# Output projection and feed-forward of a decoder layer joined into one unrolled stage

### Which function is being tuned?

```python
def xattn(...):
    ...
    out = jnp.transpose(out, (0, 2, 1, 3)).reshape(B, N, C)
    return out @ Wp + bp

def _quantize(w):
    gamma = jnp.mean(jnp.abs(w))
    return jnp.clip(jnp.round(w / (gamma + EPS)), -1.0, 1.0)

def _bitlinear(x, w):
    return jnp.matmul(x, _quantize(w).T)

def ffn(x, w1, w2, w3):                 # 512 -> 1408, twice; 1408 -> 512
    x1 = _bitlinear(x, w1)
    x2 = _bitlinear(x, w2)
    hidden = jax.nn.sigmoid(x1) * x2
    return _bitlinear(hidden, w3)

...
x = _layernorm(x + xattn(x, ctx_2048, ...))
x = _layernorm(x + ffn(x, w1, w2, w3))
```

### Which lines change?

The two functions become one, `finish_rows`, in which every chunk is written out and no engine loops. The residual rows come in four loads, with the load of w2 between them, and GpSimd adds the bias to them ahead of the projection. The first layer norm is computed per pair of tiles, right behind the pair's second tile, with the inverse root by a bit trick and three Newton steps on VectorE (`spread`) instead of ScalarE's square root. The first pair is turned and split during the projection, and every later pair inside the chunk before its own: `turn_rows` behind blocks 3 and 6, the fp16 part (`high`) on ScalarE a block later, the `remainder` on VectorE and ScalarE two blocks later. ScalarE's sums of the weights begin at tiles 0, 5 and 12, VectorE's ternary pieces at slots 4, 9 and 16, ScalarE's scaled copies at slots 5, 10 and 17; slots from 14 on are the hidden blocks of chunk 0. The last layer norm is computed per pair too, behind block 8 of the next chunk, and a tile is stored when it is normalised. In the order of the instructions, `prepare` stands behind the copy of a turned tile on ScalarE, and the norm of a pair ahead of the ternary piece on VectorE.

Old lines in long runs are left out; they stand in the listing above.

```diff
-        s = {n: sem("s_" + n) for n in "raw raw1 x t tT o y var sqrt n xt xh xr xl mass total tern low chain".split()}
-
-
-        WEIGH, TERNARY, SCALE = (None, 2, 6), (1, 6, 10), (3, 8, 12)
+        ps_1, ps_2 = pb("ps_1", [P, 2, 512]), pb("ps_2", [P, 2, 512])
+        names = ("raw1 raw2 yb t tT o y1 n1 xt xh xr xl mass total tern low u sig hid hh left hl od y2 n2 out chain").split()
+        s = {n: sem("s_" + n) for n in names}
+        YCUTS = (0, 3, 6, 10, RT)
+        s_x = [sem(f"s_x{i}") for i in range(len(YCUTS) - 1)]
+
+        WEIGH, TERNARY, LOWER = (0, 5, 12), (4, 9, 16), (5, 10, 17)
+        TURN0, TURN1 = 3, 6
+        LAST = 2
+        ROWS_AT, LN_AT = (5, 7), 8
...
+            def rows_in(i):
+                at = slice(YCUTS[i], YCUTS[i + 1])
+                sp.dma_start(y[:, at, :], x1_dram.rearrange("(t p) d -> p t d", p=P)[:, at, :]).then_inc(s_x[i], 16)
+
+            rows_in(0)
+            rows_in(1)
             sp.dma_start(raw1[:].rearrange("p (c n) -> p c n", c=DC), weight_sources(a)[1]).then_inc(s["raw1"], 16)
+            rows_in(2)
+            rows_in(3)
             sp.wait_ge(s["mass"], PC)
             sp.wait_ge(s["tern"], PC)
             w = weight_sources(a)[2]
-            sp.dma_start(raw[2][:].rearrange("p (c n) -> p c n", c=w.shape[1]), w).then_inc(s["raw"], 16)
+            sp.dma_start(raw0[:].rearrange("p (c n) -> p c n", c=w.shape[1]), w).then_inc(s["raw2"], 16)
+            for t in range(RT):
+                sp.wait_ge(s["n2"], t + 1)
+                sp.dma_start(out[t * P:(t + 1) * P, :], y[:, t, :]).then_inc(s["out"], 16)
...
-            for i in range(3):
+            def sum_up(i):
                 pool.wait_ge(s["mass"], PC * (i + 1))
                 at = slice(PC * i, PC * (i + 1))
                 pool.partition_all_reduce(total[:, at], mass[:, at], P, bass.bass_isa.ReduceOp.add)\
                     .then_inc(s["total"], 1)
 
+            pool.wait_ge(s_in, 16 * len(loads))
+            for t in range(RT):
+                for i in range(len(YCUTS) - 1):
+                    if t == YCUTS[i]:
+                        pool.wait_ge(s_x[i], 16)
+                pool.tensor_tensor(y[:, t, :], y[:, t, :], bp[:], ALU.add).then_inc(s["yb"], 1)
+                if t == 5:
+                    sum_up(0)
+            sum_up(1)
+            sum_up(2)
...
+            def turn_out(t):
+
+                later(pe, s["tT"], t)
+                for c in range(DC):
+                    ins = pe.transpose(ps_t[:, 0, c, :], xo[:, t, c * P:(c + 1) * P], ident[:])
+                ins.then_inc(s["t"], 1)
+
+            def project(t):
+
+                pe.wait_ge(s["tT"], t + 1)
+                later(pe, s["y1"], t - 1)
+                for c in range(DC):
+                    ins = pe.matmul(ps_o[:, t % 2, :], yT[:, t % 2, c, :], wp[:, c, :], start=(c == 0),
+                                    stop=(c == DC - 1))
+                ins.then_inc(s["o"], 1)
+
+            def turn_rows(u):
+
+                pe.wait_ge(s["n1"], u + 1)
+                later(pe, s["xr"], u)
+                for c in range(DC):
+                    ins = pe.transpose(ps_t[:, 1, c, :], y[:, u, c * P:(c + 1) * P], ident[:])
+                ins.then_inc(s["xt"], 1)
+
+            def up(c, m):
+
+                n = MC * c + m
+                if m == 0:
+                    pe.wait_ge(s["xl"], CT * (c + 1))
+                if n == 0:
+                    pe.wait_ge(s["low"], 2 * PC)
+                later(pe, s["hid"], n - 1)
+                for ps, w in ((ps_1, tw[0]), (ps_2, tw[1])):
+                    for q in range(2 * DC):
+                        part, k = q // DC, q % DC
+                        x = xl[:, c, k, :] if part else xh[:, k, c * CR:(c + 1) * CR]
+                        ins = pe.matmul(ps[:, n % 2, 0:CR], w[:, part, k * FFN + m * P:k * FFN + (m + 1) * P], x,
+                                        start=(q == 0), stop=(q == 2 * DC - 1))
+                ins.then_inc(s["u"], 1)
+
+            def down(c):
+
+                pe.wait_ge(s["hl"], MC * (c + 1))
+                if c == 0:
+                    pe.wait_ge(s["low"], 3 * PC)
+                    pe.wait_ge(s["y1"], RT)
+                for u in range(CT):
+                    later(pe, s["y2"], CT * (c - 1) + u + 1)
+                    for m in range(MC):
+                        for part in range(2):
+                            ins = pe.matmul(ps_o[:, u, :], (hh, hl)[part][:, c % 2, m, u * P:(u + 1) * P],
+                                            tw[2][:, part, m * D:(m + 1) * D], start=(m + part == 0),
+                                            stop=(m + part == MC))
+                    ins.then_inc(s["od"], 1)
+
             pe.wait_ge(s_in, 16 * len(loads))
             for t in range(RT + 1):
                 if t < RT:
-                    later(pe, s["tT"], t - 1)
-                    for c in range(DC):
-                        ins = pe.transpose(ps_t[:, t % 2, c, :], xo[:, t, c * P:(c + 1) * P], ident[:])
-                    ins.then_inc(s["t"], 1)
+                    turn_out(t)
                 if t >= 1:
...
+                    project(t - 1)
+                if t in (TURN0 + 2, TURN0 + 4):
+                    turn_rows((t - TURN0 - 2) // 2)
+            for c in range(NC):
+                for m in range(MC):
+                    up(c, m)
+                    if m == LAST and c >= 1:
+                        down(c - 1)
+                    if c < NC - 1 and m in (TURN0, TURN1):
+                        turn_rows(CT * (c + 1) + (m == TURN1))
+            down(NC - 1)
...
+            def lower(i, piece):
 
                 act.wait_ge(s["tern"], PC * i + piece + 1)
-                t, at = (t1, t2, t3)[i], slice(PW * piece, PW * (piece + 1))
-                act.activation(t[:, 1, at], t[:, 0, at], ACT.Copy, scale=LOW).then_inc(s["low"], 1)
-
-            for piece in range(PC):
-                weigh(0, piece)
+                at = slice(PW * piece, PW * (piece + 1))
+                act.activation(tw[i][:, 1, at], tw[i][:, 0, at], ACT.Copy, scale=LOW).then_inc(s["low"], 1)
+
+            def prepare(slot):
+
+                for at in pieces(WEIGH, slot):
+                    weigh(*at)
+                for at in pieces(LOWER, slot):
+                    lower(*at)
+
+            def high(u):
+
+                act.wait_ge(s["xt"], u + 1)
+                act.activation(xh[:, :, u * P:(u + 1) * P], ps_t[:, 1, :, :], ACT.Copy).then_inc(s["xh"], 1)
+
+            def remainder(u):
+
+                act.wait_ge(s["xr"], u + 1)
+                act.activation(xl[:, u // CT, :, u % CT * P:(u % CT + 1) * P], rest[:, u % 2, :, :], ACT.Copy,
+                               scale=1.0 / LOW).then_inc(s["xl"], 1)
+
             for t in range(RT):
                 act.wait_ge(s["t"], t + 1)
                 later(act, s["o"], t - 1)
...
+                act.activation(yT[:, t % 2, :, :], ps_t[:, 0, :, :], ACT.Copy).then_inc(s["tT"], 1)
+                prepare(t)
+                for u in range(CT):
+                    if t == TURN0 + 2 + 2 * u:
+                        high(u)
+                    if t == TURN0 + 3 + 2 * u:
+                        remainder(u)
+
+            def tail(n):
+
+                if n >= 1:
+                    c, m = (n - 1) // MC, (n - 1) % MC
+                    act.wait_ge(s["hid"], n)
+                    act.activation(hh[:, c % 2, m, :], hid[:, (n - 1) % 2, :], ACT.Copy).then_inc(s["hh"], 1)
+                if n >= 2:
+                    c, m = (n - 2) // MC, (n - 2) % MC
+                    act.wait_ge(s["left"], n - 1)
+                    act.activation(hl[:, c % 2, m, :], left[:, n % 2, :], ACT.Copy, scale=1.0 / LOW).then_inc(s["hl"], 1)
+
+            for c in range(NC):
+                for m in range(MC):
+                    n = MC * c + m
+                    act.wait_ge(s["u"], n + 1)
+                    later(act, s["hid"], n - 1)
+                    act.activation(sig[:, n % 2, :], ps_1[:, n % 2, 0:CR], ACT.Sigmoid).then_inc(s["sig"], 1)
+                    if m == 0 and c >= 2:
+                        act.wait_ge(s["od"], CT * (c - 1))
+                    tail(n)
+                    if c == 0:
+                        prepare(RT + m)
+                    if c < NC - 1:
+                        for u, at in enumerate((TURN0, TURN1)):
+                            if m == at + 1:
+                                high(CT * (c + 1) + u)
+                            if m == at + 2:
+                                remainder(CT * (c + 1) + u)
+            for n in (MC * NC, MC * NC + 1):
+                if n == MC * NC:
+                    tail(n)
+                else:
+                    act.wait_ge(s["left"], n - 1)
+                    act.activation(hl[:, (NC - 1) % 2, MC - 1, :], left[:, n % 2, :], ACT.Copy, scale=1.0 / LOW)\
+                       .then_inc(s["hl"], 1)
...
+            def spread(c, st, both):
+
```

(244 more changed lines are left out.)

30 lines of the change are left out of this document (6 added, 24 removed).

### Where does the old version spend its time?

How to read it: one execution, slowest core, us unless ns; L and a number is a source line. 1 busy time by engine, 2 the same in 40 slices (tenths; PEclk the granted TensorE clock), 3 DMA queues, 4 the chain that set the end, 5 groups by cost and what they waited for, 6 DMA issues and landing times. The chain is left out here.

```text
span 2954.6 us, 63362 instructions
## 1 busy us (share of the span) xinstructions
PE 2458.7 (83%) x22697; PEld 1394.5 (47%) x22704; DVE 2451.6 (83%) x5476; ACT 2166.3 (73%) x2732; POOL 637.7 (22%) x1514
## 2 busy tenths in 40 slices
PE   5999997989999678888888888888888788866997
PEld 2333333344444345555555555555555555543775
DVE  5888887866666589999999999999999999957334
ACT  5777775113333379999999999999999999965332
POOL 0000000012222233332333333333333333200000
PEclk9999998799999879989998998999989998987998
DMA  6000000114444489999999999999999999970001
GB/s 190 2 2 1 2 2 2 50 55 120 110 108 119 108 138 173 177 180 174 166 179 179 173 170 168 182 176 175 175 175 186 172 178 174 186 182 29 1 0 50
DMA packets 1114511, 353.83 MB, mean 120 GB/s; under 512 B 1074842, under 2 KB 1088906, under 8 KB 1114276
## 3 DMA queue, kind: packets, MB, share of 16 engines
q1 hardware_dynamic: 1114276, 350.69, 62.5%
HBM read 75.03 MB, written 39.90 MB: 39 GB/s over the span
## 5 line engine op out<-in xcount | busy, mean ns | idle before, releaser
L1232 DVE TENSOR_SCALAR_CACHE_REDUCE p_sc<-p_ps_s 128x1000 f32<-128x1000 f32 x1344 | 1516.1, 1194 | 53.3 <-PE p_ps_s L1134 46.5
L1209 ACT ACTIVATE p_e<-p_sc,p_bias,q_scales 128x3072 uint16<-128x3072 f32 x448 | 1290.9, 2882 | 84.2 <-POOL p_bias L1086 80.0
L1134 PE MATMUL p_ps_s<-p_kT,p_qs 96*128 96x500 bf16 x2688 | 859.2, 403 | 303.6 <-DVE p_sc L1232 284.6
L1162 PEld LDWEIGHTS p_ps_o<-p_vh,p_et 128*128 128x128 f16 (+1 forms) x10528 | 473.6, 98 | 351.6 <-issue 64.1
L1162 PE MATMUL p_ps_o<-p_vh,p_et 128*128 128x32 f16 (+1 forms) x10528 | 477.4, 178 | 10.4 <-DMA p_et<-p_e 5.3
L1134 PEld LDWEIGHTS p_ps_s<-p_kT,p_qs 96*128 96x128 bf16 x2688 | 164.4, 100 | 431.7 <-DVE p_sc L1232 380.7
L1145 PE MATMUL p_ps_t<-identb,p_e 128*128 128x128 bf16 x3360 | 285.6, 232 | 2.9 <-ACT p_et L1193 2.9
L783 POOL TENSOR_TENSOR p_kd<-p_kd,p_part 125x512 f32<-125x512 f32 x48 | 55.5, 1156 | 899.9 <-ACT p_part L835 899.9
L489 PE MATMUL p_ps_u<-p_pair,p_w 128*64 128x448 f32 x896 | 217.4, 585 | 21.9 <-DVE p_pair L320 18.4
L320 DVE TENSOR_SCALAR p_pair<-p_hn,p_hb 128x112 f32<-128x112 f32 x1120 | 218.1, 271 | 4.7 <-issue 2.9
L835 ACT ACTIVATE p_part<-p_kd 125x512 bf16<-125x512 f32 x48 | 30.2, 630 | 253.9 <-DVE p_kd L896 253.9
(11 more groups left out here) (180 smaller groups left out, 2938.7 us busy)
## 6 DMA issues: line engine op xcount, KB each, us to landing
k_parts_T<-p_kTs SPq DMA_DIRECT2D x96, 187.5 KB, 5.6
p_kT<-k_parts_T SPq DMA_DIRECT2D x96, 187.5 KB, 3.2
p_ctxT<-in_ctxT SPq DMA_DIRECT2D x24, 500.0 KB, 4.2
v_rows<-p_vf SPq DMA_DIRECT2D x48, 250.0 KB
p_vf<-v_rows SPq DMA_DIRECT2D x48, 192.0 KB, 3.4
p_et<-p_e SPq DMA_TRANSPOSE x448, 5.3
p_qs<-q_ints_T SPq DMA_DIRECT2D x48, 112.0 KB, 2.5
p_xa<-in_x SPq DMA_DIRECT2D x4, 896.0 KB, 9.5
```

Source lines behind the costliest of these rows:

```text
L1134: ins = pe.matmul(ps_s[:, g % 2, b, 0:MW], qs[:, h % 2, t * P:(t + 1) * P], kT[:, h % 2, g * GW + b * MW:g * GW + (b + 1) * MW], start=Tru ...
L1162: ins = pe.matmul(ps_o[:, h % 2, t * HD:(t + 1) * HD], et[0:rows, par, j, :].bitcast(FP16), vh[0:rows, h % 2, j * HD:(j + 1) * HD], start= ...
L1209: act.activation(e[:, par, lo:hi], sc[:, par, lo:hi], ACT.Exp, bias=bias[:, par:par + 1], scale=sq[:].rearrange("p h t -> p (h t)")[:, ds( ...
L1232: dve.tensor_scalar(sc[:, par, g * GW:(g + 1) * GW].rearrange("p (b n) -> p b n", b=GB), ps_s[:, g % 2, :, 0:MW], 1.0, None, ALU.mult, ALU ...
```

### What were the times without the change?

| what | value |
|---|---|
| median of 3 runs | 2953.17 us (2943.03 to 2956.5) |
| the profiled execution | 2956.38 us, span 2954.6 us, clock 0.93 |
| TensorE, VectorE, ScalarE busy in the span | 83%, 83%, 73% |
| output projection, first TensorE instruction | 2618.0 us |
| tile rows normalised from / last remainder on VectorE | 2709.9 / 2728.9 us |
| first hidden block's product on VectorE | 2734.6 us |
| 2740 to 2770 us: TensorE busy, granted clock | 29.95 of 30 us, 1.00 |
| 2850 to 2900 us: TensorE, VectorE, ScalarE busy | 49.95, 19.90, 19.92 of 50 us |
| start of one small step of the first layer norm (L62) and of the next (L63) on VectorE | 2709.08, 2709.29 us |
| last stretch of `down`, from / last layer norm from | 2927.6 / 2940.3 us |

### What did the forecast say?

TensorE was taken to bound the feed-forward, VectorE and waits the projection ahead of it. Minus 25 and minus 7, against plus 8, 5, 20 and 3, gave plus 4 us: 2957 us, range 2932 to 2978.

### Faster or slower?

Slower: a run takes 0.8% more time than it did.

The changed kernel takes 2973.05 us (2971.09 to 2974.64) against 2951.55 us; the ratio is 1.008, with a 95% interval of 1.0053 to 1.0106. It is slower by 21.5 us.

What follows compares the result with a forecast made beforehand.

Steps and rivals of the forecast that it cites:

- a gain ahead of the hidden blocks: Before the feed-forward: w3 wait and separate normalising stretch removed, norms added to the projection; effective start near 2707, not 2732: minus 25 us.
- a gain at the end: At the kernel's end: thirteen of fourteen tiles' last normalisation, 6.5 us of VectorE, goes away: minus 7 us.
- losses inside the blocks: In the feed-forward: w3's pieces plus 8, turning plus 5, norms and remainders plus 20, slow clock plus 3 us.
- six waits of 3 us: In six chunks, norm and scaling delay the next hidden block about 3 us; with the first remainder, plus 20 us.
- plus 3 for the clock: In the feed-forward: some stalls may be followed by slow matmuls on TensorE: plus 3 us.
- w3's ternary pieces in chunk 0: In chunk 0, four pieces sit between hidden blocks, 3.5 us a block instead of 1.74: plus 8 us.
- Turning the next chunk inside: Inside the feed-forward, TensorE turns twelve tiles: plus 5 us.
- The other side of the forecast: In the chunks, the down product absorbs the stalls, and the start comes at 2700: about 2925 us; over 0.5% faster: 0.25.

### Why the change made the kernel slower, and where the prediction missed

The forecast was 2957 us, plus 4, as a sum of a gain ahead of the hidden blocks (minus 25), a gain at the end (minus 7) and losses inside the blocks (plus 36). A hidden block is 16 matmuls on TensorE and VectorE's product of their results; a chunk of the rows has eleven, and the second product, `down`, follows the third. The kernel took 2973.05 us, plus 21.5, near the upper end of the range of 2932 to 2978. The losses came to 36.1 us, but that they meet the forecast so closely is partly luck, since its terms missed in both directions; the gain ahead of the blocks was less than half of the forecast.

- **The main cause: a layer norm between two hidden blocks.** The hidden blocks are the stretch that TensorE bounds (busy 190.2 of 191.0 us before), and TensorE's lead over VectorE is one block, 1.74 us. The change puts the norm of a pair with its scaling (about 3.4 us), behind a remainder of 0.7 us, between blocks 8 and 9. TensorE stood still for 2.5 us in each of chunks 1 to 5, 12.6 us in all, and after four of these waits ran on at half clock, which cost 1.6 us each (34.3 instead of 32.67 us a chunk). With only the norm moved beside the `down` product, where VectorE idled 10.5 us, the kernel took 2953.38 us: 19.7 us of the 21.5 were gone, and in the profile the hidden blocks were 18.9 us shorter (208.12 instead of 227.05 us). The prediction had this mechanism, at plus 20 for six waits of 3 us and plus 3 for the clock. There were five waits, shorter than that, and the clock cost about 6.5 us.
- **w3's ternary pieces in chunk 0, forecast plus 8** (four blocks at 3.5 instead of 1.74 us give 7.0): chunk 0 with three more blocks took 31.98 instead of 23.95 us, plus 8.0. This is read from the two traces; no run took the pieces out alone. The second pair is turned in the same stretch, and TensorE waited 4.9 us there for one of its remainders, so what the pieces cost by themselves is not shown.
- **Turning the next chunk inside, forecast plus 5:** with the norm moved away, each of five chunks still took 30.37 instead of 28.71 us, which is plus 8.3 together; the turning in chunk 0 is in the figure above. TensorE's eight transposes take 1.2 of the 1.66 us a chunk; the rest is short waits.
- **The end, forecast minus 7:** from the last hidden product to the end 20.47 instead of 29.04 us, minus 8.6. One pair is left to normalise instead of fourteen tiles; the prediction counted thirteen tiles as gone, where it is twelve, and its 6.5 us are the scaling of all fourteen.
- **The step that failed: the gain ahead of the blocks, forecast minus 25.** Measured: minus 11.1 (105.50 instead of 116.58 us from the stage's first TensorE instruction to the first hidden product). The wait for w3 and the separate normalising stretch did go, but two things stood in their place.
  First, the sum took the norm's small steps at 0.2 us throughout and gave GpSimd's bias additions no cost. While GpSimd ran eight of them late, these steps took up to 1.20 us each, and the third pair's norm grew by 7 us. Without those additions all steps took 0.16 to 0.17 us and the first hidden block came 9.5 us sooner.
  Second, the prediction saw that ScalarE, waiting in order for a ternary piece, holds back the next tile's copy, but its sum counts too little for this, and it names no cost for slow matmuls in this stretch. TensorE waited 23.3 us for copies of turned tiles, up to 6.2 us at a time, and the five projections behind waits of 3.7 to 6.2 us (one of them for a remainder) took 5.1 to 5.9 us instead of 3.6. With ScalarE's scaled copies of the ternary weights one slot later these waits fell to 8.7 us and the first hidden block came 10.8 us sooner.
  With both edits, in one execution, it came after 87.9 us, 28.6 us earlier than before. The gain was there, and these two took it; but 3.9 us of it came back as longer hidden blocks.
- **The other side of the forecast** was that the `down` product absorbs the norms. It does so only when the norm is placed beside it: a norm behind block 8 stops TensorE one block later, since the block after that needs the PSUM buffer of block 9, which VectorE has not yet read.

What stays open: the stage accounts for 16.4 us, and the medians differ by 21.5. Executions of the kernel before range from 2939 to 2960 us, and the stage's start moves by ten microseconds between kernels that are the same up to it, so this remainder is not given a cause.

### What carries over to other kernels?

Work moved from an end stretch into a loop that another engine bounds costs next to nothing only where the engine that takes it idles longer than the work lasts; look for that place in the timeline (here the 10.5 us beside each `down` product; between two blocks, 4.0 us of remainder and norm left TensorE waiting 2.5 us). When an engine with an in-order queue both makes ready what the bounding engine needs next and waits for a third engine, put the wait one slot later, as here with ScalarE's scaled copies, where the first hidden block came 10.8 us sooner. When a helper engine is given work to spare VectorE, look at the length of VectorE's small steps in the same stretch.

### What did the runs show of the hardware?

VectorE's steps with 2 elements a partition took up to 1.20 us beside GpSimd's additions, which took 1.25 to 1.26 us each as a rule; without the additions the same steps took 0.16 to 0.17 us. Not all of VectorE's instructions were slowed: the batch norm aggregate at 2649.32 us kept its 0.25 us for two, and a sum that read PSUM at 2647.88 us its 0.68. The Trainium skill, SBUF — State Buffer, section "Who interferes with whom", says that an instruction of VectorE with two SBUF inputs contends with a GpSimd instruction that reads SBUF, that one in a two-port mode contends with GpSimd too, with the port pair locked for a whole instruction, and that one with at most one SBUF input outside those modes does not contend. The trace agrees for the slowed steps with two tensor inputs in SBUF (1.18 to 1.19 us) and for the two instructions that kept their time. Whether the slowed tensor-scalar steps (0.74 and 1.20 us) ran in a two-port mode the trace does not show.

The clock after a wait is not the same each time: after the 2.5 us wait in chunk 1 of the changed kernel TensorE went on at full speed, with a granted clock of 1.00 over the whole chunk, and after waits of the same length in chunks 2 to 5 it ran about 3.5 us at half clock, the lower of its two levels (1.2 GHz), with 0.95 over the chunk. In the three other profiles with the norm in that place all five chunks took 34.1 to 34.4 us, so there the slower clock followed each of the five waits.
